# Decoder layer on eight cores: x transposed raw with the mean taken off by a product, roots applied as rows to q and k, the query bias' part of the cross scores added by products of its own, and the large loads issued behind x and the key pack

## The diff under test

x_own and x_other are transposed as they are, and a second product into the same bank subtracts the mean; the roots are turned into rows, copied to SBUF and multiplied onto q and k by VectorE and onto v by ScalarE. The head mask becomes two copies of the query weights with the other heads' columns zero (wq2). For the cross query the root is turned into rows by itself while ScalarE copies the raw product, and the bias part, now made already transposed, is multiplied with the context by products of its own, into the same banks. The cross pack is issued by ScalarE's queue behind its first copies from the key pack, and SyncE's queue issues all but x and wv once both first packs have landed. Numbers of fillers change. Declarations of tiles and semaphores are left out below.

```diff
-KEY_PACK = [("wkT", C), ("dirs", C), ("hs", 1), ("seen", 1), ("head_mask", 2), ("wq", C)]
+KEY_PACK = [("wkT", C), ("dirs", C), ("hs", 1), ("seen", 1), ("wq", C)]
...
     sp.dma_start(wv_in[:], w_v).then_inc(wv_loaded, 16)
+    sp.wait_ge(x_loaded, 16)
+    sp.wait_ge(key_loaded, 16)
...
     pool.wait_ge(ident_ready, 1)
+    link(g.memset(minus[:], 0.0))
+    diagonal(minus[:], ALU.not_equal, -1.0).then_inc(minus_ready, 1)
     link(g.memset(minus_half[:], -0.5))
+    g.memset(wq2[:], 0.0).then_inc(wq_cleared, 1)
+    rstd_of(0)
+    rstd_of(1)
     g.memset(v[:], 0.0).then_inc(v_cleared, 1)
     pool.wait_ge(v_cleared, 1)
-    rstd_of(0)
-    rstd_of(1)
...
     pe.wait_ge(ident_ready, 1)
+    pe.wait_ge(x_loaded, 16)
+    mm(bank(6)[:, 0:P], xf("x_own"), ident[:], start=True, stop=False)
+    mm(bank(5)[:, 0:P], xf("x_other"), ident[:], start=True, stop=False)
     pe.wait_ge(key_loaded, 16)
     mm(bank(4)[:, 0:C], kf("wkT"), ident[:], start=True, stop=False)
+    pe.wait_ge(minus_ready, 1)
+    pe.wait_ge(mean_ready, 1)
+    mm(bank(6)[:, 0:P], mean_var[:, 0, 0:1].to_broadcast([P, P]), minus[:], start=False, stop=True
+       ).then_inc(own_turned, 1)
     pe.wait_ge(geo_ready, 1)
     mm(bank(4)[:, 0:C], kf("wkT"), geo[:], start=False, stop=True).then_inc(wkg_filled, 1)
+    fill(FILL_MEAN, 7)
+    pe.wait_ge(mean_ready, 2)
+    mm(bank(5)[:, 0:P], mean_var[:, 1, 0:1].to_broadcast([P, P]), minus[:], start=False, stop=True
+       ).then_inc(other_turned, 1)
     pe.wait_ge(seen_ready, 2)
...
-    fill(FILL_OWN, 7)
-    pe.wait_ge(own_normed, 1)
-    tr(bank(6)[:, 0:P], xn[:, 0, :], ident[:]).then_inc(xn_turned, 1)
-    fill(FILL_OTHER, 7)
-    pe.wait_ge(other_normed, 1)
-    tr(bank(5)[:, 0:P], xn[:, 1, :], ident[:]).then_inc(xn_turned, 1)
+    def turn_root(t):
+        pe.wait_ge(rstd_ready, t + 1)
+        tr(bank(7)[:, t * P:(t + 1) * P], rstd[:, t:t + 1].to_broadcast([P, P]), ident[:]).then_inc(roots_filled, 1)
+    turn_root(0)
     pe.wait_ge(own_ready, 1)
-    mm(bank(6)[:, 0:P], kf("wq"), xnT[:, 0:P], start=True, stop=True).then_inc(q_filled, 1)
+    pe.wait_ge(wq_ready, 1)
+    for j in range(2):
+        last = mm(bank(6)[:, j * P:(j + 1) * P], wq2[:, j].rearrange("p g a d -> p (g a d)"), xcT[:, 0:P],
+                  start=True, stop=True)
+    last.then_inc(q_filled, 1)
     pe.wait_ge(wkg_ready, 1)
-    mm(bank(4)[:, 0:P], wkg[:], xnT[:, 0:P], start=True, stop=True).then_inc(k_filled, 1)
+    mm(bank(4)[:, 0:P], wkg[:], xcT[:, 0:P], start=True, stop=True).then_inc(k_filled, 1)
     pe.wait_ge(other_ready, 1)
-    mm(bank(5)[:, 0:P], wkg[:], xnT[:, P:T], start=True, stop=True).then_inc(k_filled, 1)
+    mm(bank(5)[:, 0:P], wkg[:], xcT[:, P:T], start=True, stop=True).then_inc(k_filled, 1)
+    pe.wait_ge(roots_ready, 1)
+    turn_root(1)
     pe.wait_ge(wv_loaded, 16)
-    mm(bank(7)[:, 0:C], xnT[:, 0:P], wv_in[:], start=True, stop=True)
-    mm(bank(7)[:, C:2 * C], xnT[:, P:T], wv_in[:], start=True, stop=True).then_inc(v_filled, 1)
+    pe.wait_ge(roots_ready, 2)
+    mm(bank(7)[:, 0:C], xcT[:, 0:P], wv_in[:], start=True, stop=True)
+    mm(bank(7)[:, C:2 * C], xcT[:, P:T], wv_in[:], start=True, stop=True).then_inc(v_filled, 1)
...
-    mm(bq2_bank, cf("bq").to_broadcast([P, P]), keys, start=True, stop=True).then_inc(weights_filled, 1)
+    query_bias = cf("bq").to_broadcast([P, P])
+    mm(bq2_bank[:, 0:P], cf("wkT2"), query_bias, start=True, stop=True)
+    mm(bq2_bank[:, P:P + 1], query_bias, cf("bk"), start=True, stop=True).then_inc(weights_filled, 1)
...
     tr(rden_bank, rden_wide[:], ident[:]).then_inc(rden_turned, 1)
+    mm(x1_bank, ident[:], x0[:], start=True, stop=False)
     for n in range(2, 5):
         pe.wait_ge(probsT_ready[n], 1)
     sum_heads(range(GROUPS, H)).then_inc(sum_filled, 1)
-    mm(x1_bank, ident[:], x0[:], start=True, stop=False)
+    def step(s, factor, first):
+        for half, (lo, hi, at, b) in enumerate(STEPS[s]):
+            rows = slice(half * KD, (half + 1) * KD)
+            to = BANK - (hi - lo) if half == 0 else 0
+            last = mm(bank(b)[:, to:to + hi - lo], factor[rows, 0:P], cT[rows, at:at + hi - lo],
+                      start=first, stop=not first)
+        return last
+    pe.wait_ge(cT_loaded, 16)
+    pe.wait_ge(bq_ready, 1)
+    step(1, bq2, True)
     pe.wait_ge(wout_ready, 1)
     pe.wait_ge(oT_ready, 1)
     mm(x1_bank, oT[:], wout[:], start=False, stop=True).then_inc(x1_filled, 1)
     mm(x1cT_bank, wout[:, 1:V], oT[:], start=False, stop=True).then_inc(x1cT_filled, 1)
-    fill(FILL_RAW, 0)
     pe.wait_ge(w2_ready, 1)
+    step(0, bq2, True)
     pe.wait_ge(x1cT_ready, 1)
-    mm(raw_bank, x1cT[:], w2[:], start=True, stop=True).then_inc(raw_filled, 1)
-    fill(FILL_ROW, 0)
-    pe.wait_ge(row_ready, 1)
-    tr(row_bank, qrow[:, 0:P], ident[:]).then_inc(row_turned, 1)
-    fill(FILL_QX, 0)
-    def step(s):
-        for half, (lo, hi, at, b) in enumerate(STEPS[s]):
-            rows = slice(half * KD, (half + 1) * KD)
-            to = BANK - (hi - lo) if half == 0 else 0
-            last = mm(bank(b)[:, to:to + hi - lo], qx[rows], cT[rows, at:at + hi - lo],
-                      start=True, stop=True)
-        last.then_inc(cscore_filled, 1)
-    pe.wait_ge(cT_loaded, 16)
+    mm(raw_bank[:, 0:P], w2[:, 0:P], x1cT[:], start=True, stop=True)
+    mm(raw_bank[:, P:P + 1], x1cT[:], w2[:, P:P + 1], start=True, stop=True).then_inc(raw_filled, 1)
+    pe.wait_ge(rstd_ready, 3)
+    tr(row_bank, rstd[:, 2:3].to_broadcast([P, P]), ident[:]).then_inc(roots_turned, 1)
+    fill(FILL_ROW, 2, 256, start=False)
     pe.wait_ge(qx_ready, 1)
-    step(0)
-    step(1)
+    step(0, qx, False).then_inc(cscore_filled, 1)
+    step(1, qx, False).then_inc(cscore_filled, 1)
     pe.wait_ge(wv_ready, 1)
-    step(2)
+    step(2, bq2, True)
+    step(2, qx, False).then_inc(cscore_filled, 1)
...
     act.dma_start(key_in[:], key_pack).then_inc(key_loaded, 16)
-    act.dma_start(cross_in[:], cross_pack).then_inc(cross_loaded, 16)
...
     copy(masks[:, P:T], kf("seen").to_broadcast([P, P])).then_inc(seen_ready, 1)
+    act.dma_start(cross_in[:], cross_pack).then_inc(cross_loaded, 16)
+    act.wait_ge(wq_cleared, 1)
+    weights = kf("wq").rearrange("p (g a d) -> p g a d", a=2, d=D)
+    for j in range(2):
+        last = copy(wq2[:, j, :, j, :], weights[:, :, j, :])
+    last.then_inc(wq_ready, 1)
+    act.wait_ge(own_turned, 1)
+    copy(xcT[:, 0:P], bank(6)[:, 0:P]).then_inc(own_ready, 1)
     act.wait_ge(wkg_filled, 1)
     copy(wkg[:], bank(4)[:, 0:C], scale=1.0 / math.sqrt(D)).then_inc(wkg_ready, 1)
-    act.wait_ge(centred, 1)
-    act.wait_ge(rstd_ready, 2)
-    copy(xn[:, 1, :], xc_other[:], scale=rstd[:, 1:2]).then_inc(other_normed, 1)
-    act.wait_ge(xn_turned, 2)
-    copy(xnT[:, P:T], bank(5)[:, 0:P]).then_inc(other_ready, 1)
-    act.wait_ge(q_filled, 1)
-    for j in range(2):
-        copy(q[:, j, :], bank(6)[:, 0:P], scale=kf("head_mask")[:, j:j + 1]).then_inc(q_ready, 1)
+    act.wait_ge(other_turned, 1)
+    copy(xcT[:, P:T], bank(5)[:, 0:P]).then_inc(other_ready, 1)
+    for t in range(2):
+        act.wait_ge(roots_filled, t + 1)
+        copy(roots[:, t * P:(t + 1) * P], bank(7)[:, t * P:(t + 1) * P]).then_inc(roots_ready, 1)
...
+    act.wait_ge(rstd_ready, 2)
     for t in range(2):
         last = copy(v[:, t, :, 0:3:2, :], bank(7)[:, t * C:(t + 1) * C].rearrange(
-            "p (g j d) -> p g j d", j=2, d=D))
+            "p (g j d) -> p g j d", j=2, d=D), scale=rstd[:, t:t + 1])
...
     act.wait_ge(weights_filled, 1)
+    copy(bq2[:], bq2_bank).then_inc(bq_ready, 1)
     copy(wout[:], wout_bank).then_inc(wout_ready, 1)
-    copy(w2[:], w2_bank, scale=math.sqrt(C))
-    copy(bq2[:], bq2_bank).then_inc(w2_ready, 1)
+    copy(w2[:], w2_bank, scale=math.sqrt(C)).then_inc(w2_ready, 1)
     sum_squares(2, x1_filled)
     act.wait_ge(x1cT_ready, 1)
     copy(wv2[:], wv_bank).then_inc(wv_ready, 1)
+    act.wait_ge(raw_filled, 1)
+    copy(raw[:], raw_bank).then_inc(raw_ready, 1)
...
         link(d.bn_stats(bn[:, t, :], tokens[t]))
-        link(d.bn_aggr(mean_var[:, t, :], bn[:, t, :]))
+        d.bn_aggr(mean_var[:, t, :], bn[:, t, :]).then_inc(mean_ready, 1)
+        dve.wait_ge(mean_ready, t + 1)
         d.tensor_scalar(var_eps[:, t:t + 1], mean_var[:, t, 1:2], EPS, None, ALU.add).then_inc(var_ready, 1)
-    d.tensor_scalar(xc_other[:], tokens[1], mean_var[:, 1, 0:1], None, ALU.subtract).then_inc(centred, 1)
-    dve.wait_ge(rstd_ready, 1)
-    d.tensor_scalar(xn[:, 0, :], tokens[0], mean_var[:, 0, 0:1], rstd[:, 0:1], ALU.subtract, ALU.mult
-                    ).then_inc(own_normed, 1)
-    dve.wait_ge(xn_turned, 1)
-    d.tensor_copy(xnT[:, 0:P], bank(6)[:, 0:P]).then_inc(own_ready, 1)
+    d.tensor_scalar(x0[:, 1:V], tokens[0], mean_var[:, 0, 0:1], None, ALU.subtract).then_inc(x0_ready, 1)
+    dve.wait_ge(q_filled, 1)
+    dve.wait_ge(roots_ready, 1)
+    d.tensor_tensor(q[:], bank(6)[:, 0:2 * P].rearrange("p (j t) -> p j t", j=2),
```

(46 more changed lines are left out.)

## The program it belongs to

```python
x = x + self_attention(layernorm(x), w_qkv, w_out, head_scales)     # 8 heads of 16, causal, 128 channels
x = x + cross_attention(layernorm(x), ctx, ctx, Wq,bq,Wk,bk,Wv,bv)  # 1601 keys of 64 channels, one head of 128
x = x + experts(layernorm(x))                                       # 8 experts and a shared one, 128->512->128, top 2
# self_attention: scores = q k^T / 4 + head_scale * (q[:3].dir)(k[:3].dir); causal mask; softmax; @ v @ w_out
# layernorm(x) = (x - mean) / sqrt(var + 1e-5), without gain or bias
# experts: shared expert + top-2 mix, divided by its largest absolute value in a row (+ 1e-6)
```

## The kernel as it stood

| what | before |
| --- | --- |
| time, median of 3 runs | 49.74 us (49.71 to 49.90) |
| the profiled execution: its own time | 49.98 us |
| its span (slowest core; all cores 47.4 to 48.2) | 48.2 us |
| TensorE busy | 42.6 us (88% of the span) |
| VectorE, ScalarE, GpSimd busy | 25.8, 25.7, 7.0 us |
| chain of waits, share of the span | TensorE 72%, VectorE 8%, DMA 8%, ScalarE 2%, GpSimd 1% |
| granted TensorE clock, mean of the two dies | 0.993, 1.000 |

### Profiler output for the unedited kernel

How to read it: one execution, slowest core, us unless ns; L and a number is a source line. 1 busy time by engine, 2 the same in 40 slices (tenths; PEclk the granted TensorE clock), 3 DMA queues, 4 the chain that set the end, 5 groups by cost and what they waited for, 6 DMA issues and landing times.

```text
span 48.2 us, 1064 instructions; the slowest of 8 cores (47.4 to 48.2 us)
## 1 busy us (share of the span) xinstructions
PE 42.6 (88%) x387; PEld 36.8 (76%) x387; DVE 25.8 (54%) x84; ACT 25.7 (53%) x88; POOL 7.0 (15%) x25
## 2 busy tenths in 40 slices
PE   1997999999999887996999999999999999999300
PEld 1885979549955766785887789999999999999200
DVE  0008523499980243597880412892698994276520
ACT  0661347389968330009864941199999967620000
POOL 5651960000000040000000031019200000000000
PEclk9999999999999999999999999999999999999997
DMA  0499599999999999998960000000000000000001
GB/s 0 61 342 222 181 270 316 300 337 265 306 357 337 320 326 337 347 340 261 272 172 29 0 0 0 7 7 0 0 0 0 0 0 0 0 14 0 0 0 54
DMA packets 1733, 6.96 MB, mean 144 GB/s; under 512 B 320, under 2 KB 832, under 8 KB 1344
## 3 DMA queue, kind: packets, MB, share of 16 engines
q1 hardware_dynamic: 1440, 6.43, 44.9%
q10 hardware_dynamic: 288, 0.46, 2.7%
HBM read 6.83 MB, written 0.07 MB: 143 GB/s over the span
## 4 chain that ended last, share of the span: by engine, by line
PE 72%; DVE 8%; DMA 8%; issue 2%; ACT 2%; POOL 1%; DVEq 0%; POOLq 0%
PE even L512 17%; PE odd L525 17%; DMA key_in<-key_pack 8%; PE even L375 4%; PE even L467 4%; PE odd L387 3%; DVE nmax L716 3%; PE even L459 3%; PE odd L473 2%; ACT cprobs L603 2%; PE odd L331 2%; PE odd L459 1%; PE even L439 1%; PE even L357 1%; PE odd L316 1%
## 5 line engine op out<-in xcount | busy, mean ns | idle before, releaser
L525 PE MATMUL odd<-expert_in,hid 128*128 128x128 f32 x72 | 9.1, 276 | 0.0
L525 PEld LDWEIGHTS odd<-expert_in,hid 128*128 128x128 f32 x72 | 8.6, 192 | 0.0
L639 ACT ACTIVATE hid<-even,ffn_in 128x128 f32<-128x128 f32 x24 | 6.5, 377 | 1.1 <-PE even L512 1.1
L512 PE MATMUL even<-x3T,expert_in 128*128 128x128 f32 x48 | 6.4, 277 | 0.0
L512 PEld LDWEIGHTS even<-x3T,expert_in 128*128 128x128 f32 x48 | 5.8, 192 | 0.0
L316 PE MATMUL odd<-zeros 128*128 128x128 bf16 x41 | 4.8, 279 | 1.0 <-DVE zeros L654 1.0
L271 POOL TENSOR_TENSOR rstd<-var_eps,minus_half 128x1 f32<-128x1 f32 x4 | 2.2, 549 | 22.3 <-ACT squares L556 20.9
L316 PEld LDWEIGHTS odd<-zeros 128*128 128x128 bf16 x41 | 4.0, 131 | 1.2 <-DVE zeros L654 1.0
L639 ACT ACTIVATE hid<-pre,ffn_in 128x128 f32<-128x128 f32 x12 | 3.6, 387 | 1.1 <-DVE pre L759 1.1
L795 DVE SCALAR_TENSOR_TENSOR acc<-odd,mix,acc 128x128 f32<-128x128 f32 x8 | 2.8, 350 | 2.1 <-PE odd L525 2.0
L603 ACT ACTIVATE cprobs<-even,shift 128x512 f32<-128x512 f32 x2 | 1.4, 682 | 4.1 <-DVE shift L724 4.1
(11 more groups left out here) (185 smaller groups left out, 77.9 us busy)
## 6 DMA issues: line engine op xcount, KB each, us to landing
expert_in<-expert_w SPq DMA_DIRECT2D x3, 1536.0 KB, 16.0
down_b_in<-down_b SPq DMA_DIRECT2D x1, 576.0 KB, 21.4
crows<-ctx_rows SPq DMA_DIRECT2D x1, 416.0 KB, 6.7
cT<-ctxT SPq DMA_DIRECT2D x1, 400.5 KB, 5.7
cross_in<-cross_pack ACTq DMA_DIRECT2D x1, 257.5 KB, 3.9
key_in<-key_pack ACTq DMA_DIRECT2D x1, 194.0 KB, 3.9
x_in<-x_pack SPq DMA_DIRECT2D x1, 128.0 KB, 3.0
wv_in<-w_v SPq DMA_DIRECT2D x1, 64.0 KB, 3.6
```

The source lines that it names most:

```text
L512: last = mm(up_bank[e % 4][:, i * P:(i + 1) * P], up_in(e, i), x3cT[:] if e < UNSCALED else x3T[:], start=True, stop=True)
L525: last = mm(b, hid[:, e % 4, i, :], down_in(e, i), start=(i == 0), stop=(e < E and i == IT - 1))
L639: a.activation(hid[:, e % 4, i, :], pre[:, e, i, :] if e < UNSCALED else up_bank[e % 4][:, i * P:(i + 1) * P], ACT.Gelu, bias=ff("up_b")[: ...
```

## On the chip

Slower: a run takes 2.0% more time than it did.

| what | before | after |
| --- | --- | --- |
| time, median | 49.82 us (49.71 to 49.92) | 50.86 us (50.64 to 50.92) |
| ratio after to before, 95% interval | | 1.020 (1.0165 to 1.0235) |
| profiled execution: its time, its span | 49.98, 48.2 us | 50.92, 49.1 us |
| spans of the eight cores | 47.4 to 48.2 us | 47.4 to 49.1 us |
| TensorE, VectorE, ScalarE busy on the slowest core | 42.6, 25.8, 25.7 us | 44.0, 25.2, 26.5 us |

Some executions of a kernel are slow, more than 1.5% above its fastest: the ratios and the medians given are of the others, except for the kernel without the mean products, of whose four executions (49.59, 50.33, 50.37 and 50.43 us) the last two count as slow and are kept.

A forecast was written before the change was run, and what follows sets the result against it. The expert half was taken as bound by TensorE, with a latency chain ahead of it from key pack to cross query. Terms -0.64 + 0.2 - 0.4 + 0.05 = -0.79 us took 49.74 to 48.95 us, between 48.4 and 49.5.

The forecast's parts named there:

- Start to first score: From kernel start to the first score: first score at 8.05 us instead of 8.69, 0.64 us gained.
- The second root: Before the first score: turned only behind both key products, copied, used for k, awaited by value products; no separate size.
- Loads: At the start: with cross pack and cT held back, the key pack comes 0.45 us earlier.
- Before x1: Ahead of the projection: x0 product and one bias step now stand there, charged 0.2 us for both.
- Cross query: Between root and transpose: the 0.35 us VectorE operation goes, so the first cross scores gain 0.4 us.
- Third step: Bias for the third step doubles about 0.4 us of TensorE work where only fillers ran; charged 0.05 us.
- The rival named as strongest: Cross pack lands late, stalling TensorE in self-attention, or longer ScalarE row: 1.2 us lost, 50.2 us; slower overall had 0.08.

## Afterwards

### Why the prediction was wrong

**The main cause.** The change puts more work into TensorE's row, the instructions that it carries out one behind another, between the landing of x and the first score (the first product of q and k), and makes that row the bound of the start on every core. At the kernel's start TensorE runs at its lower clock for a while that differs from core to core: in the changed kernel a fp32 product of 128 columns took 0.43 us until 4.0 us on the quickest core and until 7.0 us on the slowest, and 0.22 us after. Where the row has no gaps, a late rise costs half of all the time spent at the low clock: by these lengths an estimated 1.4 us for the 2.8 us between the first x product and the rise on the slowest core, which was 1.72 us behind the fastest and had started the row 0.22 us later. So first scores lay between 7.93 and 9.65 us. In the kernel before the clock rose at just as different times, 3.9 to 6.7 us, and yet the first scores lay between 7.91 and 8.69: the core that rose first reached its own at 8.60, behind a late x (first used at 4.46 us) and its norming on VectorE, GpSimd and ScalarE, and one that rose last at 8.23. The slowest of eight cores sets the time. With only the start changed, the kernel took 50.60 us against 49.79. 0.96 us of the 1.07 us by which the slowest core's experts start later are there already at the first score.

**Start to first score: predicted 8.05 us, measured 9.65.** This step failed. It was priced by when the key pack lands and by ScalarE's row, and TensorE's row was not added up. It was no surprise to be had only on the chip: the timeline before showed a key weight product of the same stretch, one fp32 product in two instructions, at 0.77 us, twice what such a product takes later:

```profile
4.72 0.77 PE L331 MATMUL odd<-ident,key_in 128*128 128x128 f32 x2 [0.35 <-DMA key_in<-key_pack]
...
8.05 0.39 PE L350 MATMUL odd<-wv_in,xnT 128*128 128x128 f32 x2
```

The row before held two fp32 products and two one-instruction transposes up to the turned x, the new one six fp32 products; q takes two products instead of one, and each root a transpose. For the cores whose clock rises by 4.5 us, 8.05 came near (7.93 to 8.25), but by chance: TensorE's row bound them too. The slowest core had to be priced. With the mean taken off by VectorE and one transpose for each half, the kernel took 50.15 us, 0.71 less; with only the two mean products left out, its first scores came about 0.5 us sooner.

**The second root was named, but not as a stop of TensorE.** It is turned behind the k products, into the bank of the first, and the value products wait for its copy: TensorE stands from 8.59 to 9.04 us on the slowest core and just as long on the fastest. With both roots turned ahead and copied at once the kernel took 50.35 us, 0.51 less: this wait makes about half of the loss. The two repairs were measured each alone; that their gains add up was not tried.

**Loads: predicted 0.45 us earlier for the key pack, measured 0.31** in the mean of the cores (4.29 to 3.98 us), of which at most 0.10 is owed to holding the large loads back: with them issued as before and the rest of the change, the key pack was used at 4.08 us. No run explains the remainder. In the end it was worth nothing: that kernel took 50.84 us. A row that starts sooner on a core with a late rise spends more of itself at the low clock.

**Before x1: predicted +0.2 us, measured +0.38.** The x0 product ahead of the head sums costs its full 0.23 us, the bias step nearly nothing. 0.12 us come from a product not counted: the bias weights now need two (the second of one column) in the row of head transposes.

**Cross query: predicted -0.4 us, measured -0.34. Third step: predicted +0.05, measured +0.08.** Mechanism and size were right. With the part behind the start alone, the kernel took 49.59 us against 49.79; its own stretch was 0.08 us longer than before, so that gain is not explained by it. In its profile the latest first score came at 8.36 us instead of 8.69.

**The rival named as strongest** had the longer ScalarE row or a late cross pack behind 50.2 us. ScalarE's row did not set the time: left as it is, the time fell by 0.71 us once TensorE had less to do. The cross pack was issued 3.1 us later (1.16 to 4.26 us) and landed 1.7 us ahead of its first product. That the time came out above even 50.2 us was TensorE's doing.

### What to carry to other kernels

Price a change near the start by the row of each engine, TensorE's with the product lengths that the trace shows in that same stretch, and on the core whose clock rises last. Where that row has no gap, a product there is worth its length at the high clock and an idle wait its own length; moving work from a waiting VectorE onto TensorE pays only where TensorE has a gap. And compare the spread of the cores of before and after: here a fast core that was unchanged beside a slow one that was 1 us later pointed to the start, since every stretch from there to the experts took the same time on all cores.

### What the runs showed of the hardware

The clock's rise is not tied to anything in the kernel that these traces show. Cores with the same instructions from 0.99 us on rose between 4.0 and 7.0 us, and between 3.9 and 6.7 us in the kernel before. The two kernels differ in their numbers of fillers; no run varied these alone. A break in TensorE's work is not the reason for a late rise: core 7 of the changed kernel had none up to 6.68 us and rose at about 7.0 (its chain):

```profile
3.09 0.85 PE odd L327 x8
3.94 0.71 PE odd L342 x2
4.66 0.43 PE odd L343 x2
...
6.36 0.32 PE odd L327 x3
6.68 0.41 PE odd L354 x2
```

The Trainium skill, page "TensorE: Matmul & The Clock Gate", section "What's actually happening", says that the gate starts out at the lower level and that its timing does not start anew with a kernel, so that the moment of the rise varies, by 500 ns either way. The traces agree with the first (on every core TensorE starts at its lower level; three of its products on zeros take 0.32 us ahead of the rise and 0.17 us behind it), and the second fits them; the spread here was 3.0 us over the eight cores of one execution.

The granted clock of the profile did not show this low stretch: it read 1.000 on cores 1 and 7, which ran at half speed until 7 us.
